# Attention part of a sandwich block on 8 cores: order of evictions, statistics and transposes changed

## The chip, the cores and the metric

The kernel runs on 8 cores of one Trainium2 chip. Each core has TensorE (matmuls, transposes), VectorE (DVE), ScalarE (ACT), GpSimd (POOL), SyncE (SP) and DMA queues. The metric is the device time of the slowest core in microseconds (us).

## The reference

The input is `Z`, 4 x 2048 x 2048 in float32. For each batch element:

```python
x = Z + layernorm(attn(layernorm(Z)))          # along the last axis
x = x + layernorm(ffn(layernorm(x)))
# attn, with X the first 256 rows and Y the rest:
scores = (B X)^T (C X);  att = relu(scores);  att[2047, 2047] = 0
X_out = X + A (X att);   Y_out = Y + r * (Y att)
# ffn, with 5632 inner features and ternary weights:
out = (silu(x Wg^T * gs) * (x Wu^T * us)) Wd^T * ds
```

## The kernel before

Core c takes batch element c // 2 and one half (1024) of its rows: 8 blocks of 128 rows ("dt"), worked on in the order `ORD = [2, 3, 0, 1, 4, 5, 6, 7]`; below, i counts places in this order. Every core also loads the first 256 rows of its batch element (`xtop`) for the scores. No core talks to another.

All instructions are put into one list per engine in the order of the Python program, and each engine works its list off in order (class `Prog`). A list entry carries the tokens that it waits for. So the order in which helpers are called sets the order on every engine.

Start: `xtop` comes in 4 pieces, statistics and normalization give `Xn` (bf16, lines 244 to 264), and the small product `gT` (lines 233 to 242) folds B and C. `V` is `gT` times `Xn`, in 4 quarters q of 512 columns (lines 369 to 384).

Scores: `score_mm(q, nt)` (line 389) makes a 128 x 512 tile from two matmuls into one of two PSUM banks `SB`, and ScalarE (nt even) or VectorE (nt odd) evicts it with a relu to `att`. There are 4 quarters of 16 tiles.

Per block i: `prep_stats` (line 272: four `bn_stats`, then small ops), `prep_scale` (288), `prep_cast` (309: x minus its mean as bf16 in `pc`, one instruction of 2048 columns), `prep_tr` (320: 16 transposes into the banks `TRB`, two evictions to `xT`; the blocks dt 0 and 1 take three small matmuls for each of 16 tiles, which mixes in `A`, and four evictions). `pc` is one buffer: the next cast waits for the last transpose of the block before. Then `t0_mm(i, q, nt)` (414): 16 matmuls with `att` for each q into one of four banks, `epi(i, q)` (428) evicts them on VectorE. `square1`, `norm_a_*`, `x1`, `square2`, `norm_b_*` (441 to 515) are the two norms behind it; `x1` writes the row block to `xr` and `spill`s it by DMA, `norm_b_ac` writes the normalized bf16 block `lc`, and `ltr(i)` (517) transposes it into `lnfT` through `TRB`. `xr` has 4 slots: `load_x(i + 3)` waits for the spill and the last reader of block i - 1.

The order around the change is written out by hand, lines 550 to 631: the four score quarters, each joined with the attention matmuls of blocks 0 and 1, the prep steps between; then blocks 0 and 1's rest; then the loop over i = 2 to 7 (line 605).

Feed-forward: `gu` (644) makes two groups of 16 matmuls and their silu and product, `down` the second product, in 10 blocks of inner features. Its first units (lines 727 to 743) run between the norms and transposes of the last two row blocks.

Of the kernel before, what the change touches and what calls it, by code (L numbers as in the profile page):

```python
# [101 lines left out]
def build_nc():  # L102
# [217 lines left out]
    def prep_tr(i):  # L320
# [4 lines left out]
        if dt >= 2:  # L325
            for g in range(2):
                bk = TRB[g]
                for k in range(8):
                    nt = g * 8 + k
                    t = pg.pe(lambda e, bk=bk, k=k, nt=nt: e.transpose(  # L330
                        bank16(bk)[:, k * P:(k + 1) * P],
                        pc[:, nt * P:(nt + 1) * P], idm[:, 0, :]),
                        [cast_tok[i], idm_ld, *tok_bank[bk]] if k == 0 else (),
                        sig=(k == 7))
# [4 lines left out]
                outs.append(ev)
        else:  # L340
            for g in range(4):
                bk = TRB[g % 2]
                for k in range(4):
                    nt = g * 4 + k
                    o = ps[:, bk, k * P:(k + 1) * P]
                    pg.pe(lambda e, o=o, nt=nt: e.matmul(
                        o, pc[:, nt * P:(nt + 1) * P], idm[:, 1, :],
                        start=True, stop=False),
                        [cast_tok[i], idm_ld, amx_t, *tok_bank[bk]]
                        if k == 0 else (), sig=False)  # L350
                    for jt in range(2):
                        t = pg.pe(lambda e, o=o, nt=nt, jt=jt: e.matmul(
                            o, Xn[:, jt, nt * P:(nt + 1) * P],
                            amixb[:, jt, dt * P:(dt + 1) * P],
                            start=False, stop=(jt == 1)),
                            sig=(k == 3 and jt == 1))
                ev = evict(("scalar", "vector")[g % 2],
                           xT[:, dt, g * 4:g * 4 + 4, :],
# [613 lines left out]
```

How the kernel before makes its waits and increments, by code:

```python
                def body(eng, ename=ename):  # L81
                    seen = {}
                    for after, fn, sem, n in self.lists[ename]:
                        for tok in after:
                            if tok is None:
                                continue
                            s, v = tok
                            if v > seen.get(s, 0):
                                eng.wait_ge(self.sems[s], v)
                                seen[s] = v
                        if fn is None:
                            continue
                        ins = fn(eng)
                        if sem is not None:
                            ins.then_inc(self.sems[sem], n)
```

## Time and profile before

| | us |
|---|---|
| median of 3 runs | 1165.25 (1162.68 to 1165.48) |
| profiled execution | 1165.04, its span 1163.5 on the slowest core (core 7) |
| TensorE busy | 1088.9 (94%) |
| VectorE busy | 409.1 (35%) |
| ScalarE busy | 220.8 (19%) |

The busy share is a mean over stages. The profiled execution cuts into an attention part, up to about 226 us, and a feed-forward part. A row of the stage view has the stretch, its length, then the busy time of TensorE's matmuls (PE), its weight loads (PEld), DVE, ACT and POOL with the number of instructions, the granted TensorE clock, the share of the DMA engines and their GB/s.

### The profile page before, as it was taken

What the parts mean: (1) busy time and instruction counts of PE and PEld (TensorE: products, weight loads), DVE (VectorE), ACT (ScalarE), POOL (GpSimd) and SP (SyncE); (2) the same over time, 40 slices, a digit from 0 to 9 for tenths busy, and PEclk for the clock granted to TensorE, in tenths of its full rate; (3) what the DMA queues carried; (4) which work ended last, traced back from release to release, by engine and by line L of the source; (5) the groups of instructions that cost most, each with busy time, mean ns of one, the idle gap of its engine ahead of it and who ended that gap; (6) DMA issues with size and microseconds to landing.
All of it is one profiled execution on the core that took longest, in us unless ns stands there. A gap on an engine that the chain in (4) does not pass through costs nothing.

```text
span 1163.5 us, 12818 instructions; the slowest of 8 cores (1155.2 to 1163.5 us)
## 1 busy us (share of the span) xinstructions
PE 1088.9 (94%) x5204; PEld 496.7 (43%) x5204; DVE 409.1 (35%) x518; ACT 220.8 (19%) x305; POOL 46.9 (4%) x92
## 2 busy tenths in 40 slices
PE   2778898999999999999999999999999999999992
PEld 0234444444444444444444444444444444444441
DVE  4444565321322233223232232322323323221398
ACT  2433565641000000000000000000000000000165
POOL 0000000001000000000001001000000000000000
PEclk9889899999999999999999999999999999999997
DMA  7400355528733643535526428228237335251255
GB/s 220 101 1 1 133 149 154 145 73 126 128 50 58 110 73 59 103 57 84 97 37 106 76 37 142 40 37 145 37 57 124 61 57 101 71 112 71 73 187 211
DMA packets 18922, 107.64 MB, mean 93 GB/s; under 512 B 2224, under 2 KB 2352, under 8 KB 9136
## 3 DMA queue, kind: packets, MB, share of 16 engines
q0 software_dynamic: 12672, 69.21, 35.1%
q1 hardware_dynamic: 5760, 36.70, 8.6%
q10 hardware_dynamic: 432, 0.91, 0.4%
q8 instruction: 42, 0.69, 0.2%
q14 instruction: 16, 0.13, 0.0%
HBM read 159.24 MB, written 16.78 MB: 151 GB/s over the span
## 4 chain that ended last, share of the span: by engine, by line
PE 82%; DVE 6%; DMA 4%; issue 4%; ACT 3%; DVEq 0%; SPq 0%; ACTq 0%
PE ps L661 26%; PE ps L650 26%; PE ps L703 23%; PE ps L420 5%; PE ps L392 2%; DMA xr<-x 2%; DVE bn L275 1%; DMA xr<-xtop 1%; DVE acc L800 1%; DMA x1sp<-xr 1%; ACT pc L311 1%; DVE acc L721 1%; DVE acc L850 1%; ACT lc L513 1%; DVE vp L432 0%
## 5 line engine op out<-in xcount | busy, mean ns | idle before, releaser
L661 PE MATMUL ps<-lnfT,wr 128*128 128x512 bf16 x1408 | 318.3, 379 | 0.0
L650 PE MATMUL ps<-lnfT,wr 128*128 128x512 bf16 x1408 | 318.3, 379 | 0.0
L703 PE MATMUL ps<-dwb,hdn 128*128 128x512 bf16 x1408 | 315.8, 379 | 0.0
L721 DVE TENSOR_TENSOR acc<-acc,ps 128x2048 f32<-128x2048 f32 x71 | 162.5, 2288 | 182.2 <-PE ps L703 182.2
L675 DVE SCALAR_TENSOR_TENSOR hdn<-ps,cpks,sg 128x512 bf16<-128x512 f32 x88 | 66.1, 751 | 427.1 <-PE ps L661 418.3
L661 PEld LDWEIGHTS ps<-lnfT,wr 128*128 128x128 bf16 x1408 | 137.5, 98 | 166.4
L703 PEld LDWEIGHTS ps<-dwb,hdn 128*128 128x128 bf16 x1408 | 137.5, 98 | 166.4
L650 PEld LDWEIGHTS ps<-lnfT,wr 128*128 128x128 bf16 x1408 | 137.4, 98 | 165.9
L655 ACT ACTIVATE sg<-ps,cpks 128x512 bf16<-128x512 f32 x88 | 60.5, 687 | 773.0 <-PE ps L650 773.0
L420 PE MATMUL ps<-att,xT 128*128 128x512 bf16 x512 | 123.9, 387 | 1.8 <-DVE xT L318 1.0
L420 PEld LDWEIGHTS ps<-att,xT 128*128 128x128 bf16 x512 | 50.4, 99 | 63.2 <-issue 7.8
L392 PE MATMUL ps<-V,Xn 128*128 128x512 bf16 x128 | 41.4, 412 | 12.9 <-ACT att L400 11.2
L76 POOL DMA_DIRECT2D wr<-gu x44 | 23.5, 533 | 626.7 <-PE ps L661 508.3
L76 POOL DMA_DIRECT2D dwb<-dw x44 | 23.4, 547 | 360.5 <-PE ps L703 233.5
L402 DVE TENSOR_SCALAR att<-ps 128x512 bf16<-128x512 f32 x32 | 22.1, 691 | 35.0 <-PE ps L392 35.0
L432 DVE SCALAR_TENSOR_TENSOR vp<-ps,sS,xr 128x512 f32<-128x512 f32 x32 | 23.8, 748 | 22.6 <-PE ps L420 22.6
L392 PEld LDWEIGHTS ps<-V,Xn 128*128 128x128 bf16 x128 | 11.7, 103 | 34.5 <-issue 27.9
L719 DVE COPY acc<-ps 128x2048 f32<-128x2048 f32 x8 | 18.3, 2292 | 21.1 <-PE ps L703 21.1
L400 ACT ACTIVATE att<-ps 128x512 bf16<-128x512 f32 x32 | 19.1, 595 | 32.5 <-PE ps L392 32.5
L476 DVE SCALAR_TENSOR_TENSOR xr<-vp,rN,xr 128x2048 f32<-128x2048 f32 x8 | 18.8, 2352 | 7.6 <-ACT rN L468 7.6
L807 ACT ACTIVATE lnfT<-acc 128x2048 bf16<-128x2048 f32 (+1 forms) x11 | 15.9, 1442 | 28.2 <-DVE acc L800 28.2
L275 DVE BATCH_NORM_STATS2 bn<-xr 128x6 f32<-128x512 f32 x32 | 19.7, 681 | 3.8 <-DMA xr<-x 3.8
(82 smaller groups left out, 285.9 us busy)
## 6 DMA issues: line engine op xcount, KB each, us to landing
wr<-gu POOLq DMA_DIRECT2D x44, 1024.0 KB, 9.9
dwb<-dw POOLq DMA_DIRECT2D x44, 512.0 KB, 16.4
xr<-x SPq DMA_DIRECT2D x8, 1024.0 KB, 7.0
x1sp<-xr SPq DMA_DIRECT2D x8, 1024.0 KB, 4.5
x1r<-x1sp SPq DMA_DIRECT2D x8, 1024.0 KB, 6.8
y<-acc SPq DMA_DIRECT2D x7, 1024.0 KB, 4.9
xr<-xtop SPq DMA_DIRECT2D x4, 512.0 KB, 13.5
x1r<-dsr SPq DMA_DIRECT2D x1, 1024.0 KB, 4.8
```

The lines of the kernel that those rows point to most:

```text
L76: return self.put(eng, lambda e: e.dma_start(out, in_), after, sem, 16)
L275: t = pg.dv(lambda e, c=c: e.bn_stats(bn6[:, c, :], xr[:, sl, c * MQ:(c + 1) * MQ]), [x_ld[i], st_tok.get(i - 1)])
L392: t = pg.pe(lambda e, jt=jt: e.matmul(ps[:, bk, :], Xn[:, jt, nt * P:(nt + 1) * P], V[:, jt, q * MQ:(q + 1) * MQ], start=(jt == 0), stop=( ...
L402: r = pg.dv(lambda e: e.tensor_scalar_max(out, ps[:, bk, :], 0.0), [t])
L420: t = pg.pe(lambda e: e.matmul(ps[:, bk, :], xT[:, dt, nt, :], att[:, nt, q * MQ:(q + 1) * MQ], start=(nt == 0), stop=(nt == NT - 1)), [*x ...
L432: v_epi[(i, q)] = pg.dv(lambda e: e.scalar_tensor_tensor(vp[:, i % 2, qs], ps[:, bk, :], sS[:, dt:dt + 1], xr[:, sl, qs], ALU.mult, ALU.ad ...
L650: t = pg.pe(lambda e, ht=ht: e.matmul(ps[:, gb, :], wr[:, s, 0, ht * P:(ht + 1) * P], lnfT[:, h, ht, :], start=(ht == 0), stop=(ht == HT - ...
L655: sl_t[n] = pg.ac(lambda e: e.activation(sg[:, n % 2, :], ps[:, gb, :], AF.Silu, scale=cpk[:, C_GS + gi:C_GS + gi + 1]), [t, hd_t.get(n - ...
L661: t = pg.pe(lambda e, ht=ht: e.matmul(ps[:, ub, :], wr[:, s, 1, ht * P:(ht + 1) * P], lnfT[:, h, ht, :], start=(ht == 0), stop=(ht == HT - ...
L675: hd_t[n] = pg.dv(lambda e: e.scalar_tensor_tensor(hdn[:, hs, h * MQ:(h + 1) * MQ], ps[:, ub, :], cpk[:, C_US + gi:C_US + gi + 1], sg[:, n ...
L703: t = pg.pe(lambda e, gi=gi, li=li, hc=hc: e.matmul(ps[:, banks[hc], :], hdn[:, gi % HS, tt * P:(tt + 1) * P], dwb[:, gi % DS, hc * MQ:(hc ...
L721: acc_t[tt] = pg.dv(lambda e: e.tensor_tensor(dst, dst, src, ALU.add), [t, acc_t[tt]])
```

## The change

Work of the attention part changes place, and some instructions change their size:

- `xtop` comes in 6 pieces (1024, 512 and 512 columns of each half), the mixing matrix in a DMA of its own behind the first two x blocks, its cast inside score stage 1. `Xn` is made in quarters, one half of the rows on DVE, the other on ScalarE.
- `V` quarters are made one by one, quarter q + 1 inside score stage q.
- Scores use four banks, and one relu evicts two tiles (1024 columns). Matmuls of `t0_mm` wait for the relu of their own tile.
- `prep_stats` becomes `stats_chunk` (one `bn_stats`) and `stats_end`; `prep_cast` takes one half of the columns. `TRB` is (4, 5), shared with the scores, and a new `LNB` (6, 7) serves `ltr`. The mixed blocks use banks 4 to 7 and two evictions of 1024 columns.
- `phase(q, side, ts)` joins a score stage with attention matmuls and with side work at given pairs of tiles.
- In the loop, block i + 1 (was i + 2) is prepared: statistics chunks between the ops of the norm of block i - 1, casts behind `ltr(i - 2)`, transposes behind the matmuls of quarter 2, ahead of `norm_b` of block i - 1.
- The second feed-forward unit goes ahead of `ltr` of block 6.

```diff
-    T0B, SB, TRB = (0, 1, 2, 3), (4, 5), (6, 7)
+    T0B, SB, TRB, LNB = (0, 1, 2, 3), (4, 5, 6, 7), (4, 5), (6, 7)
...
+    XCUT = [(0, R), (R, R + MQ), (R + MQ, D)]
     xtop_ld = {}
-    for half in range(2):
-        hs = slice(half * R, (half + 1) * R)
+    for k, (lo, hi) in enumerate(XCUT):
         for jt in range(2):
-            xtop_ld[(jt, half)] = pg.dma(
-                "sync", f"xt{jt}{half}", xr[:, 2 + jt, hs],
-                t_xtop.ap()[jt * P:(jt + 1) * P, hs])
-    bc_ld = pg.dma("scalar", "bc", stg[:, :, :, :], t_bc.ap())
+            xtop_ld[(jt, k)] = pg.dma(
+                "sync", f"xt{jt}{k}", xr[:, 2 + jt, lo:hi],
+                t_xtop.ap()[jt * P:(jt + 1) * P, lo:hi])
+    bc_ld = pg.dma("scalar", "bc", stg[:, 0:2, :, :], t_bc.ap()[:, 0:2])
     idm_ld = pg.dma("scalar", "idm", idm[:, :, :], t_idm.ap())
...
+    nb = pg.dv(lambda e: e.scalar_tensor_tensor(
+        nbx[:, :], mvx[:, 1, 0:1], -1.0, rx[:, 1:2], ALU.mult, ALU.mult),
+        [mvx_t, t])
     xn_t = {}
-    for half in range(2):
-        hs = slice(half * R, (half + 1) * R)
-        for jt in range(2):
-            xn_t[(jt, half)] = pg.dv(lambda e, jt=jt, hs=hs: e.tensor_scalar(
-                Xn[:, jt, hs], xr[:, 2 + jt, hs], mvx[:, jt, 0:1],
-                rx[:, jt:jt + 1], ALU.subtract, ALU.mult), [t])
-    load_x(2, [xn_t[(1, 1)]])
-    load_x(3, [xn_t[(1, 1)]])
-
-
-    st_tok, cast_tok, s_tok, e1_tok = {}, {}, {}, {}
+    for q in range(NQ):
+        qs = slice(q * MQ, (q + 1) * MQ)
+        xn_t[(0, q)] = pg.dv(lambda e, qs=qs: e.tensor_scalar(
+            Xn[:, 0, qs], xr[:, 2, qs], mvx[:, 0, 0:1], rx[:, 0:1],
+            ALU.subtract, ALU.mult), [t])
+        xn_t[(1, q)] = pg.ac(lambda e, qs=qs: e.activation(
+            Xn[:, 1, qs], xr[:, 3, qs], AF.Identity, scale=rx[:, 1:2],
+            bias=nbx[:, :]), [nb])
+    load_x(2, [xn_t[(0, 3)]])
+    load_x(3, [xn_t[(1, 3)]])
...
+    def stats_chunk(i, c):
+        sl = xslot[i]
+        st_tok[i] = pg.dv(lambda e: e.bn_stats(
+            bn6[:, c, :], xr[:, sl, c * MQ:(c + 1) * MQ]),
+            [x_ld[i], st_tok.get(i - 1)])
+
+    def stats_end(i):
+        dt = ORD[i]
         t = pg.dv(lambda e: e.bn_aggr(
-            mv1[:, dt, :], bn6[:, :, :].rearrange("p a b -> p (a b)")), [t])
+            mv1[:, dt, :], bn6[:, :, :].rearrange("p a b -> p (a b)")),
+            [st_tok[i]])
         st_tok[i] = t
-        nm = pg.dv(lambda e: e.tensor_scalar_mul(
+        nm_tok[i] = pg.dv(lambda e: e.tensor_scalar_mul(
             nmu1[:, dt:dt + 1], mv1[:, dt, 0:1], -1.0), [t])
...
+    def prep_cast(i, half):
         dt, sl = ORD[i], xslot[i]
-        cast_tok[i] = pg.ac(lambda e: e.activation(
-            pc[:, :], xr[:, sl, :], AF.Identity, bias=nmu1[:, dt:dt + 1]),
-            [nm, *pc_free])
+        hs = slice(half * R, (half + 1) * R)
+        cast_tok[(i, half)] = pg.ac(lambda e: e.activation(
+            pc[:, hs], xr[:, sl, hs], AF.Identity, bias=nmu1[:, dt:dt + 1]),
+            [nm_tok[i], *pc_free])
...
+        for g in range(2):
+            if dt >= 2:
+                banks = (TRB[g],)
+                src = bank16(TRB[g])
+            else:
+                banks = (4 + 2 * g, 5 + 2 * g)
...
+        bk = SB[nt % 4]
...
+        out = att[:, nt - 1:nt + 1, q * MQ:(q + 1) * MQ]
+        src = ps[:, bk - 1:bk + 1, :]
+        if nt % 4 == 1:
+            r = pg.ac(lambda e: e.activation(out, src, AF.Relu), [t])
         else:
-            r = pg.dv(lambda e: e.tensor_scalar_max(out, ps[:, bk, :], 0.0),
-                      [t])
-        tok_bank[bk] = (r,)
+            r = pg.dv(lambda e: e.tensor_scalar_max(out, src, 0.0), [t])
+        tok_bank[bk - 1] = tok_bank[bk] = (r,)
...
+            [att_tok[(q, nt)], *((*xT_t[i], *tok_bank[bk]) if nt == 0 else ())],
...
+    def t0_pe(i, q):
+        for nt in range(NT):
+            t0_mm(i, q, nt)
+
+    def t0(i, q):
+        t0_pe(i, q)
+        epi(i, q)
+
...
+    def phase(q, side, ts):
+
+
+        done = {t: 0 for t in ts}
+        for nt in range(NT):
+            score_mm(q, nt)
+            if nt % 2 == 1:
+                for f in side.get(nt // 2, ()):
+                    f()
+            for t in ts:
+                i, tq, lo = t
+                if nt >= lo:
+                    upto = -(-(nt + 1 - lo) * NT // (NT - lo))
+                    for k in range(done[t], upto):
+                        t0_mm(i, tq, k)
+                    done[t] = upto
+
+    v_mm(0, (0, 1))
+    c0, c1, c2, c3 = (chunks(i) for i in range(4))
+    phase(0, {1: [c0[0], c0[1]], 2: [c0[2]], 3: [c0[3], lambda: ends(0)],
+              4: [lambda: v_mm(1, (2, 3)), lambda: prep_cast(0, 0)],
+              6: [lambda: prep_cast(0, 1)]}, [])
+    phase(1, {0: [c1[0]], 1: [lambda: prep_tr(0), c1[1]],
+              2: [amix_cast], 3: [c1[2], c1[3], lambda: ends(1)],
+              4: [lambda: v_mm(2, (2, 3)), lambda: prep_cast(1, 0)],
+              6: [lambda: prep_cast(1, 1)]}, [(0, 0, 4)])
+    phase(2, {0: [lambda: prep_tr(1), lambda: epi(0, 0)], 1: [c2[0]],
+              2: [c2[1]], 3: [lambda: v_mm(3, (3, 0)), c2[2]], 4: [c2[3]],
+              5: [lambda: ends(2), lambda: prep_cast(2, 0)],
+              6: [lambda: prep_cast(2, 1)]}, [(0, 1, 0), (1, 0, 2)])
     load_w(0, [x_ld[3]])
     load_w(1, [x_ld[3]])
-    for nt in range(NT):
-        score_mm(3, nt)
-        t0_mm(0, 2, nt)
-        t0_mm(1, 1, nt)
+    phase(3, {0: [lambda: epi(0, 1)], 1: [lambda: epi(1, 0)],
+              2: [lambda: square1(0, 0), c3[0]], 3: [c3[1]], 4: [c3[2]],
+              5: [c3[3]], 6: [lambda: ends(3)]}, [(0, 2, 0), (1, 1, 2)])
+    prep_tr(2)
+    prep_cast(3, 0)
+    prep_cast(3, 1)
     epi(0, 2)
     epi(1, 1)
     square1(1, 0)
...
-        norm_a_dv(p)
+        nxt = chunks(i + 1) if 2 < i < DT - 1 else None
+        norm_a_sum(p)
+        if nxt:
+            nxt[0]()
+            nxt[1]()
+        norm_a_var(p)
         norm_a_ac(p)
+        if nxt:
+            nxt[2]()
         x1(p)
+        if nxt:
+            nxt[3]()
+            ends(i + 1)
         square2(p)
         t0(i, 0)
-        if i + 2 < DT:
-            nm = prep_stats(i + 2)
-            prep_scale(i + 2)
         t0(i, 1)
         ltr(i - 2)
+        if nxt:
+            prep_cast(i + 1, 0)
+            prep_cast(i + 1, 1)
+        t0_pe(i, 2)
+        if i + 1 < DT:
+            prep_tr(i + 1)
         norm_b_dv(p)
-        if i + 2 < DT:
-            prep_cast(i + 2, nm)
         norm_b_ac(p)
         if i + 3 < DT:
             load_x(i + 3, [spill[p], lnf_done[p]])
         square1(i, 0)
-        t0(i, 2)
-        if i + 2 < DT:
-            prep_tr(i + 2)
+        epi(i, 2)
         t0(i, 3)
         square1(i, 1)
         if i == 5:
     norm_a_ac(last)
     x1(last)
     square2(last)
+    gu(0, 1, *units[0][1])
     ltr(last - 1)
-    gu(0, 1, *units[0][1])
     norm_b_dv(last)
     norm_b_ac(last)
     for gi, i in ((2, 4), (3, 5), (4, 6), (5, 7)):
```

## Rows read from the trace of the kernel before

**Rows 1.** Engine use by stage, core 7: stretch, length, then busy time (x instructions).
```profile
29.50:42.20 12.70, 9.54 (x33) 2.41 (x32) 5.53 (x8) 6.67 (x10) 1.21 (x2) 1.00 0.73 143
42.20:62.40 20.20, 14.78 (x65) 5.55 (x64) 9.06 (x17) 7.67 (x10) 0.00 (x0) 0.83 0.23 48
62.40:85.10 22.70, 17.36 (x82) 7.56 (x80) 10.10 (x21) 8.07 (x12) 0.00 (x0) 0.85 0.00 1
85.10:104.30 19.20, 16.82 (x113) 8.85 (x112) 9.05 (x17) 6.98 (x12) 0.00 (x0) 1.00 0.00 0
104.30:122.70 18.40, 10.84 (x80) 6.92 (x81) 9.38 (x24) 8.24 (x13) 0.00 (x0) 0.83 0.14 58
122.70:139.20 16.50, 15.15 (x83) 7.20 (x82) 10.16 (x29) 9.28 (x12) 0.00 (x0) 0.99 0.34 128
139.20:191.10 51.90, 47.28 (x288) 23.88 (x288) 31.29 (x84) 32.98 (x43) 2.12 (x4) 1.00 0.60 163
191.10:226.50 35.40, 35.37 (x192) 17.61 (x193) 15.75 (x42) 20.66 (x30) 1.59 (x3) 0.95 0.53 123
251.30:1130.00 878.70, 878.70 (x4075) 397.56 (x4073) 261.40 (x196) 80.15 (x111) 41.25 (x79) 1.00 0.45 83
```
**Rows 2.** Who waited for whom, core 7, first 260 us: total, times, longest.
```profile
PE ps L392 <- ACT att L400: 11.2, 6, 4.9
PE ps L346 <- ACT xT L317: 9.1, 2, 7.5
```
**Rows 3.** Spans and granted clock by core.
```profile
core 4: 1155.2 us, clock 0.983
core 7: 1163.5 us, clock 0.983
```
**Rows 4.** Order of time, core 7, start: start, duration, instruction, idle before it.
```profile
16.03 2.59 DVE L247 BATCH_NORM_STATS2 bnx<-xr 128x6 f32<-128x512 f32 x4 [0.24 <-DMA xr<-xtop]
...
20.14 2.98 DVE L262 TENSOR_SCALAR Xn<-xr,mvx,rx 128x1024 bf16<-128x1024 f32 x4 [0.79 <-ACT rx L256]
```
**Rows 5.** Order of time, TensorE of core 7.
```profile
29.57 1.74 PE L392 MATMUL ps<-V,Xn 128*128 128x512 bf16 x4
...
49.87 1.01 PE L392 MATMUL ps<-V,Xn 128*128 128x512 bf16 x2 [4.62 <-ACT att L400]
...
54.93 0.60 PE L392 MATMUL ps<-V,Xn 128*128 128x512 bf16 x2
...
191.13 1.62 PE L330 MATMUL ps<-idms,pc 128*128 128x128 bf16 x16 [3.58 <-ACT pc L311]
...
204.94 13.98 PE L420 MATMUL ps<-att,xT 128*128 128x512 bf16 x64
...
250.41 1.05 PE L523 MATMUL ps<-idms,lc 128*128 128x128 bf16 x16 [2.07 <-ACT lc L513]
```
**Rows 6.** Groups by line and form, core 7: busy, mean ns, idle before.
```profile
L402 DVE TENSOR_SCALAR att<-ps 128x512 bf16<-128x512 f32 x32 | 22.1, 691 | 35.0 <-PE ps L392 35.0
L275 DVE BATCH_NORM_STATS2 bn<-xr 128x6 f32<-128x512 f32 x32 | 19.7, 681 | 3.8 <-DMA xr<-x 3.8
L317 ACT COPY xT<-ps 128x1024 bf16<-128x1024 bf16 x6 | 6.0, 997 | 1.9 <-PE ps L330 1.9
L230 ACT CAST amixb<-stg 128x512 bf16<-128x512 f32 x1 | 0.6, 612 | 0.0
```
**Rows 7.** Costliest groups of the page.
```profile
L719 DVE COPY acc<-ps 128x2048 f32<-128x2048 f32 x8 | 18.3, 2292 | 21.1 <-PE ps L703 21.1
```
**Rows 8.** Order of time, ScalarE of core 7, two turns of the loop.
```profile
163.19 0.20 ACT L468 ACTIVATE rN<-lnA 128x1 f32<-128x1 f32 x1
...
169.64 2.00 ACT L311 ACTIVATE pc<-xr,nmu 128x2048 bf16<-128x2048 f32 x1 [0.78 <-DVE e L283]
...
179.48 0.20 ACT L468 ACTIVATE rN<-lnA 128x1 f32<-128x1 f32 x1
...
245.93 1.28 ACT L506 ACT_TABLE_LOAD   x1 [1.27 <-DVE vb L499]
```

More of the change, by code:

```diff
@@ L240, in build_nc @@
         g_t.append(pg.ac(lambda e, kt=kt: e.copy(
-            gT[:, kt, :], ps[:, TRB[kt], 0:J]), [t]))
-        tok_bank[TRB[kt]] = (g_t[-1],)
-    for half in range(2):
+            gT[:, kt, :], ps[:, LNB[kt], 0:J]), [t]))
+        tok_bank[LNB[kt]] = (g_t[-1],)
+    for k, (lo, hi) in enumerate(XCUT):
         for jt in range(2):
-            for c in (2 * half, 2 * half + 1):
+            for c in range(lo // MQ, hi // MQ):
                 t = pg.dv(lambda e, jt=jt, c=c: e.bn_stats(
                     bnx[:, jt, c, :], xr[:, 2 + jt, c * MQ:(c + 1) * MQ]),
-                    [xtop_ld[(jt, half)]])
+                    [xtop_ld[(jt, k)]])
     for jt in range(2):
@@ L324, in prep_tr @@
         outs = []
[L325 to L333, printed above, removed]
-                        sig=(k == 7))
-                ev = evict(("scalar", "vector")[g],
-                           xT[:, dt, g * 8:g * 8 + 8, :],
-                           bank16(bk).rearrange("p (k c) -> p k c", c=P), [t])
-                tok_bank[bk] = (ev,)
[L339 to L358, printed above, removed]
-                           ps[:, bk, :].rearrange("p (k c) -> p k c", c=P),
-                           [t])
-                tok_bank[bk] = (ev,)
-                outs.append(ev)
@@ new lines, in prep_tr @@
+        for g in range(2):
[4 more added lines that the diff above has]
+                banks = (4 + 2 * g, 5 + 2 * g)
+                src = ps[:, 4 + 2 * g:6 + 2 * g, :].rearrange(
+                    "p b c -> p (b c)")
+            for k in range(8):
+                nt = g * 8 + k
+                w = ([cast_tok[(i, g)], idm_ld,
+                      *(t for bk in banks for t in tok_bank[bk])]
+                     if k == 0 else ())
+                if dt >= 2:
+                    t = pg.pe(lambda e, src=src, k=k, nt=nt: e.transpose(
+                        src[:, k * P:(k + 1) * P],
+                        pc[:, nt * P:(nt + 1) * P], idm[:, 0, :]), w,
+                        sig=(k == 7))
+                    continue
+                o = ps[:, banks[k // 4], (k % 4) * P:(k % 4 + 1) * P]
+                pg.pe(lambda e, o=o, nt=nt: e.matmul(
+                    o, pc[:, nt * P:(nt + 1) * P], idm[:, 1, :],
+                    start=True, stop=False), [*w, amx_t[0]], sig=False)
+                for jt in range(2):
+                    t = pg.pe(lambda e, o=o, nt=nt, jt=jt: e.matmul(
+                        o, Xn[:, jt, nt * P:(nt + 1) * P],
+                        amixb[:, jt, dt * P:(dt + 1) * P],
+                        start=False, stop=(jt == 1)),
+                        sig=(k == 7 and jt == 1))
+            ev = evict(("scalar", "vector")[g],
+                       xT[:, dt, g * 8:g * 8 + 8, :],
+                       src.rearrange("p (k c) -> p k c", c=P), [t])
+            for bk in banks:
+                tok_bank[bk] = (ev,)
+            outs.append(ev)
@@ L363, in prep_tr, with v_mm @@
         pc_free[:] = [t]
-        xT_t[i] = outs[-2:]
-    nm0 = prep_stats(0)
-    prep_scale(0)
+        xT_t[i] = outs
+    amx_t = []
     v_t = {}
-    for q in range(NQ):
+    def v_mm(q, banks):
         for jt in range(2):
-            bk = T0B[(q * 2 + jt) % 4]
+            bk = banks[jt]
             for kt in range(2):
@@ L460, in norm_a_dv @@
             va[:, c], q1s[:, c], 1.0 / D, va[:, c], ALU.mult, ALU.add),
-            [a, b])
+            [va_t[i], b])
+    def norm_a_dv(i):
+        norm_a_sum(i)
+        norm_a_var(i)
     def norm_a_ac(i):
@@ L547, in load_dw @@
                            t_dw.ap()[gi * P:(gi + 1) * P, :], after)
-    for nt in range(NT):
-        score_mm(0, nt)
-    prep_tr(0)
-    nm = prep_stats(1)
-    prep_scale(1)
-    prep_cast(1, nm)
-    for nt in range(NT):
-        score_mm(1, nt)
-        t0_mm(0, 0, nt)
-    epi(0, 0)
-    prep_tr(1)
-    nm = prep_stats(2)
-    prep_cast(2, nm)
-    prep_scale(2)
-    for nt in range(NT):
-        score_mm(2, nt)
-        t0_mm(0, 1, nt)
-        t0_mm(1, 0, nt)
-    epi(0, 1)
-    epi(1, 0)
@@ L570, in build_nc, with chunks, ends, amix_cast @@
-    square1(0, 0)
-    prep_tr(2)
+    def t0_pe(i, q):
[4 more added lines that the diff above has]
+        epi(i, q)
+    def chunks(i):
+        return [lambda c=c: stats_chunk(i, c) for c in range(4)]
+    def ends(i):
+        stats_end(i)
+        prep_scale(i)
+    def amix_cast():
+        amx_t.append(pg.ac(lambda e: e.copy(
+            amixb[:, :, :], stg[:, 2, :, :]), [amx_ld]))
+    def phase(q, side, ts):
[12 more added lines that the diff above has]
+                    done[t] = upto
@@ L580, in build_nc @@
     square1(1, 0)
-    nm = prep_stats(3)
-    prep_cast(3, nm)
-    prep_scale(3)
-    def t0(i, q):
-        for nt in range(NT):
-            t0_mm(i, q, nt)
-        epi(i, q)
     t0(0, 3)
```

47 lines of the change are left out of this document (19 added, 28 removed).

## The prediction

> **What bounds the kernel now.** I read the stages first. From 251.3 to 1130.0 us TensorE is busy for all of the 878.7 us at clock 1.00, and nothing of the change runs there [rows 1]. The time to be had lies ahead of it. Matmuls stand for 0.22 us each at 512 columns (64 in 13.98 us) and 0.43 us at the half level (4 in 1.74 us) [rows 5]; a 128-column transpose takes a quarter, 0.056 us. From the first score matmul (29.57) to the first feed-forward matmul (226.5) TensorE has 128 score and 512 attention matmuls (138 us) and 16 transposes or mixing triples per block plus the transposes for the feed-forward part (16 us), 154 us in 197: 43 us are lost. The stage rows say where: 20.2 us hold 11.3 of work, 22.7 hold 14.7, 19.2 hold 16.5, 18.4 hold 9.6 [rows 1], in the second to fifth row, and the first score stage holds 6.9 in 12.7. Then I looked for who ends the waits: relu evictions 11.2 us, the longest 4.9, and copies of the transposed block 9.1, the longest 7.5 [rows 2]. Those are not slow evictions: a relu or a copy stands on its engine behind statistics (4 x 0.62 us), a 2 us cast, or the whole norm chain. Each long hole is paid again in clock: after 4.62 us idle the pairs take twice their time from 49.87 to 54.9 [rows 5], and the granted clock of three stages is 0.83 to 0.85 [rows 1]. The cores end between 1155.2 and 1163.5 us [rows 3]; the slowest sets the time.
>
> **The change, part by part** (core 7; the stage ends of before are 20.14, 29.57, 42.2, 62.5, 85.1, 104.3, 122.8, 139.2, 226.5).
>
> Start. The last pieces of the top rows shrink to 512 columns, so two statistics instead of four stand behind the last landing: 2 x 0.65 us of the 2.59 [rows 4]. The bc load drops 256 KB ahead of it, and two more DMAs are issued on SP ahead of the x loads, whose first reader comes 3 us after the normalization even before, without a wait for it. Gain 1.3 us, up to 2.3 if the last piece lands earlier; 0 on a core whose pieces came apart. I take 1.7: normalization starts at 18.4.
>
> Normalization and V. Before, all four V quarters, four normalizations, the statistics of block 0 and eight evictions stood ahead of the first score, 20.14 to 29.57, 9.4 us [rows 4, 5]. After, only quarter 0: a tiny bias op and its hand-over 0.35, ScalarE on 512 columns 0.61 [rows 6], 4 matmuls at the half level 1.7, hand-over 0.3, eviction 0.7, hand-over 0.15: 3.9 us. Gain 5.5. The other 12 V matmuls (2.6 us) come back in the score stages below.
>
> Score stage 0. Evictions take two banks. DVE: 691 ns for 512 columns [rows 6] and 2292 for 2048 [rows 7] give 1.22 us for 1024; ScalarE 1.0 (the copy of 1024 [rows 6]). Before, one bank turned every 12.7 / 8 = 1.59 us for two tiles [rows 1]: 0.43 of matmuls, 0.69 of eviction, so some 0.45 of hand-overs. A pair of banks then turns in 0.86 + 1.22 + 0.45 = 2.5 us per four tiles, against 3.2. Four turns are 10; but the first two run at the half level (3.4 each), V quarter 1 adds 0.9 and the statistics of block 0 on DVE push two evictions by about 0.5. I take 13.2, bounds 10.5 (full clock at once) and 16: loss 0.5.
>
> Score stage 1. Work: 32 + 16 + 4 matmuls and 16 transposes, 12.1 us. The transposes now use the relu's banks 4 and 5: the next score pair there waits for relu, transposes and both copies, until about 4.7 us after the stage's start with 1.7 + 0.9 done. From there 44 matmuls, 9.5 us, and the DVE work (4 relus 4.6, statistics 2.5 + 0.5, copies 1.3) has 14 us to lie in. 14.3, and 1 for evictions that come late behind two statistics and their end: 15.3 against 20.3. Gain 5.0. No hole is longer than 2 us, so I keep the clock at its full level; if it falls, 5 us are half lost: bounds 14 to 18.
>
> Score stage 2. 68 matmuls and 16 transposes, 15.6 us; transposes wait for the relu of banks 4 and 5, 1.4, copies 0.5: 17.5 against 22.6. Gain 5.1, bounds 16 and 20.
>
> Score stage 3 and the mixed block. 64 matmuls 13.8 + 0.5; then 48 small matmuls, in four banks instead of two, so that they no longer wait for an eviction half way, 2.7 + 0.2: 17.2 against 19.2. Gain 2.0. After it t0(0,3) and t0(1,2) run as 32 matmuls, 6.9 us, where before 7.5 us of waiting [rows 2] and the other mixed block lay between: 18.4 becomes 6.9. Gain 11.5. That wait was a copy standing behind norm and square of block 0; the copy of block 3 now waits behind block 1's instead, but in loop turn i = 2, with 16 matmuls of t0(2,3) not needing it. In that turn mixing costs 2.7 and 0.5 of waiting for banks 6 and 7: 14.7 + 3.2 = 17.9 against 16.5. Loss 1.5.
>
> Loop i = 3 to 7. Before, turns take 16.29 us [rows 8] for 15.6 of TensorE work, twice 19.3 or more, where the statistics wait for a load (3.8 us [rows 6]) and TensorE 3.58 us for the cast, with slow matmuls behind it [rows 5]. After, a block's statistics come one turn later relative to its load, so the load has some 10 us of slack, and the 0.78 us for which the cast waited [rows 8] go. The 16.29 are themselves the chain of ScalarE through one turn (root, norm product on DVE, square, copy, cast, second root, cast, two squares). In it the copy of the transposed block (1.0) [rows 6] leaves its place behind the cast, and the 0.78 go; in their stead the second root waits, behind the cast, for the transposes' second half 0.45, DVE's copy 0.7, three small DVE ops and hand-overs about 0.7, 1.85 together: 16.29 - 1.0 - 0.78 + 1.85 = 16.4 us (bounds 15.6, which is TensorE's, and 17.2, if nothing but the 0.78 went and the 1.85 came whole). That is above 15.6. So the cast of the next block ends 0.8 us after TensorE wants it, each turn, 1.35 in the first. Chunks of statistics between the norm's ops hide in its hand-overs. Sum from 139.2: 80.6 of work + 3.75 = 84.4 against 87.3. Gain 3.0, bounds 0 (turns of 17.2) and 6.7 (no wait).
>
> Feed-forward start. Unit 1 goes ahead of the transposes of block 6, so ScalarE and DVE see its silu ahead of a copy. The second root's table load waits for the variance [rows 8], which comes 0.3 us earlier, as DVE does unit 1's product sooner but the copy then stands ahead of the variance. Of the 2.07 us wait [rows 5] 1.8 stay. Gain 0.3, bounds 0 and 0.7.
>
> Sum: 1.7 + 5.5 - 0.5 + 5.0 + 5.1 + 2.0 + 11.5 - 1.5 + 3.0 + 0.3 = 32.1 us. The profiled execution took 1165.04 us (span 1163.5 and 1.5 around it), 0.2 below the median of the three runs. 1165.04 - 32.1 = 1132.9, so 1133 us. If every wait inside the score stages and the loop but the bank turns went, it would be 1128.
>
> **Rivals.**
> A. Clock. Stages 0 and 1 run with a gap in every turn, now with V and transposes between them. For it: in three stages the clock was 0.83 [rows 1]. Against it: the first score stage of before, with 6.9 us of work in 12.7 and a gap at each pair, stood at 1.00, and slow matmuls stand behind idle stretches of 3.6, 4.6, 4.9 and 7.5 us, of which none should be left. If it held the half level through stages 0 and 1: 36 matmuls at 0.43 are 15.5, with waits 16 (+2.8), and 52 with transposes 24 with 1 wait (+9): 1133 + 11.5 = 1144.5. The Trainium skill has this as a rule in "TensorE: Matmul & The Clock Gate", section "A second HAM failure mode: psum-queue depth-cycling": cycling through PSUM banks leaves TensorE idle so often that its clock swings. The trace of before speaks against it for this kernel by that first stage; by the rule the time would be rival A's.
> B. The loop's chain on ScalarE is longer than I have it, 17.6 us per turn: the cast of each next block, and the norm of the one before, each wait for the other's copy. For it: ScalarE is already the tighter engine there (33 of 51.9 us busy with every op in a chain [rows 1]). Four turns by 1.2, and 1 in turn 2: 1139.
> C. Side work in front of relus on DVE: statistics of 0.62 us each hold back the eviction, four banks cannot cover it, and stages 0 to 2 keep 3 us each of before's waits. For it: DVE has 9 to 10 us of work in each of these stages, which shrink to 13 to 17. 1142.
> D. Slower than before. Place: all four score stages and the blocks after them. If the gaps never let the clock up, each matmul there costs 0.21 us more; the gain of 32 is gone from 152 such matmuls on, and the score stages have 232: + 49 us, 1182. Against it: in 85.1 to 104.3 the clock is 1.00 with the same mix [rows 1].
> E. The change does no more than its start: the blocks' order shifts the waits, and the norm chain of blocks 0 and 1 still ends at the same time. 1133 + 25 = 1158. Against it: the 7.5 us wait's releaser is emitted elsewhere.
>
> **How the numbers follow.** Forecast (1129 to 1137) 0.70; A 0.07, B 0.10, C 0.08, D 0.02, E 0.03. The range 1128 to 1143 holds the forecast, B, C and the near part of A. A difference of 0.3% (3.5 us) is what can be told from none. Faster takes all but D and a little of E, 0.97; within 0.3% 0.01; slower 0.02.
>
> **What would show it.** First score matmul near 22 us; stage ends near 35, 51, 68 and 83; first feed-forward matmul near 195. No wait over 2 us of TensorE after the first V matmul, clock 1.00 in the windows from 35 on. Turns of the loop 16.2 to 16.6 us between two roots. Statistics never wait for a load of x. A transposes' wait for the cast of about 0.8 us three times. From the first feed-forward matmul on, the same length as before to 0.5 us. I am wrong if granted clock falls in the score stages, if the loop turns take over 17 us, or if a relu waits on DVE over 1.5 us.

## The result, and the profile after

The changed kernel takes 1129.34 us (median of 4, 1128.55 to 1129.96) against 1165.37; the ratio of the mean times is 0.967 with a 95% interval of 0.959 to 0.974. One of the four runs of the kernel before took 1179.27 us, counts as a fast one and pulls this ratio down; by the medians it is 0.969. Run again beside the kernel before on another chip (label e_same) it is 1128.93, ratio 0.969 (0.968 to 0.970). So it is 36 us faster, where 32 were forecast: sign and place were right, the sum was too small by some 4 us, and the time lies at the low edge of the range.

Spans and granted clock of the changed kernel, by core:

```profile
core 1: 1124.4 us, clock 0.993
core 6: 1127.9 us, clock 0.991
```

The cores end within 3.5 us, where they were 8.3 apart [rows 3]. Engine use by stage on core 6, the slowest, columns as in [rows 1] (length, PE, PEld, DVE, ACT, POOL, clock, DMA share, GB/s):

```profile
22.00:34.00 12.00, 10.29 (x36) 3.67 (x37) 7.07 (x12) 6.34 (x7) 1.20 (x2) 1.00 0.69 188
34.00:48.50 14.50, 12.97 (x70) 6.20 (x71) 9.58 (x15) 8.60 (x10) 0.00 (x0) 1.00 0.77 129
48.50:65.20 16.70, 15.30 (x81) 7.02 (x80) 9.68 (x18) 6.78 (x9) 0.00 (x0) 1.00 0.00 0
65.20:82.50 17.30, 16.77 (x111) 9.05 (x114) 10.61 (x19) 7.93 (x11) 0.00 (x0) 1.00 0.00 1
82.50:89.40 6.90, 6.87 (x32) 3.14 (x32) 3.99 (x12) 5.00 (x8) 0.00 (x0) 1.00 0.01 2
89.40:106.80 17.40, 17.27 (x126) 9.85 (x128) 9.11 (x21) 10.06 (x13) 0.00 (x0) 1.00 0.52 182
106.80:189.90 83.10, 80.66 (x470) 40.74 (x479) 51.25 (x138) 56.47 (x77) 3.19 (x6) 1.00 0.64 152
```

Set against [rows 1]: the clock column is 1.00 throughout, where three stages had 0.83 to 0.85 (for the first matmuls of the first row the column is no guide, as said below), and the same work of DVE (9 to 10 us a stage) now lies in stages of 14 to 17 us instead of 19 to 23. What is left of TensorE's waits after the first V matmul:

```profile
PE ps L400 <- DVE att L414: 2.2, 3, 1.3
PE ps L350 <- ACT pc L322: 1.9, 5, 0.4
PE ps L542 <- ACT lc L532: 1.8, 1, 1.8
PE ps L350 <- ACT att L412: 1.3, 1, 1.3
PE ps L400 <- ACT xT L328: 0.8, 1, 0.8
```

The 11.2 and 9.1 us of [rows 2] are gone, no hole is over 1.8 us, and no load of x is waited for. In order of time on TensorE: first V matmul, first score, first attention matmul behind the first mixed block, first feed-forward matmul:

```profile
19.27 1.87 PE L382 MATMUL ps<-Xn,gT 128*128 128x512 bf16 x4 [9.90 <-DVE Xn L267]
22.08 4.74 PE L400 MATMUL ps<-V,Xn 128*128 128x512 bf16 x12 [0.94 <-DVE V L329]
...
82.53 17.21 PE L431 MATMUL ps<-att,xT 128*128 128x512 bf16 x78
...
189.91 3.62 PE L697 MATMUL ps<-lnfT,wr 128*128 128x512 bf16 x16
```

The first 4 V matmuls take 1.87 us, the half level as in the row of four in [rows 5]; the first 12 scores take 4.74, where the full level gives 2.6 and the half level 5.2, so most of them run at the half level too. The profile's clock column says 1.00 there all the same, in this kernel and in the kernel before: for these matmuls only the durations show the level. (In e_best below, where matmuls ran at the full level before them, it shows 0.74.)

### The profile page after: what moved, and what is told of

It is laid out like the page before. It is cut to its first block, busy times and chain, and to the rows that moved or that the text cites. A ratio compares the mean times of both kernels' runs of the same rounds, so it can differ in the third digit from the quotient of the medians.

```text
span 1127.9 us, 12633 instructions; the slowest of 8 cores (1124.4 to 1127.9 us)
## 1 busy us (share of the span) xinstructions
PE 1072.3 (95%) x5101; PEld 495.4 (44%) x5204; DVE 405.0 (36%) x501; ACT 222.3 (20%) x299; POOL 47.0 (4%) x92
## 4 chain that ended last, share of the span: by engine, by line
PE 85%; DVE 6%; ACT 4%; issue 4%; DMA 1%; SPq 0%; DVEq 0%; ACTq 0%
PE ps L697 27%; PE ps L708 27%; PE ps L750 24%; PE ps L431 5%; PE ps L400 2%; DVE acc L847 1%; DMA xr<-xtop 1%; ACT lc L532 1%; DVE xr L495 1%; DVE acc L897 1%; ACT pc L322 1%; DVE acc L768 1%; ACT lc L455 1%; DVE bn L282 0%; PE ps L350 0%
## 5 line engine op out<-in xcount | busy, mean ns | idle before, releaser
L431 PE MATMUL ps<-att,xT 128*128 128x512 bf16 x498 | 118.4, 379 | 0.9
L400 PE MATMUL ps<-V,Xn 128*128 128x512 bf16 x124 | 37.0, 398 | 4.6 <-DVE att L414 2.2
L414 DVE TENSOR_SCALAR att<-ps 128x1024 bf16<-128x1024 f32 x16 | 19.6, 1223 | 17.6 <-PE ps L400 17.5
L412 ACT ACTIVATE att<-ps 128x1024 bf16<-128x1024 f32 x16 | 16.4, 1022 | 22.5 <-PE ps L400 19.8
```

Source lines behind the costliest of these rows:

```text
L400: t = pg.pe(lambda e, jt=jt: e.matmul(ps[:, bk, :], Xn[:, jt, nt * P:(nt + 1) * P], V[:, jt, q * MQ:(q + 1) * MQ], start=(jt == 0), stop=( ...
L431: t = pg.pe(lambda e: e.matmul(ps[:, bk, :], xT[:, dt, nt, :], att[:, nt, q * MQ:(q + 1) * MQ], start=(nt == 0), stop=(nt == NT - 1)), [at ...
```

## The experiments

Beside each time stands a measure that the landing of the top rows does not disturb: from the start of the normalization (first write of `Xn`) to the first feed-forward matmul. It is 171.7 us on all eight cores of the changed kernel (171.65 to 171.78) and 200.6 to 206.4 before. It is read from one profiled execution of each kernel.

**e_lump: side work in one piece behind each score stage.**

```diff
+    phase(0, {4: [lambda: v_mm(1, (2, 3))], 7: lump(0, c0)}, [])
+    phase(1, {1: [lambda: prep_tr(0)], 2: [amix_cast],
+              4: [lambda: v_mm(2, (2, 3))], 7: lump(1, c1)}, [(0, 0, 4)])
...
```

> The changed kernel, but the statistics, their end and the two half casts of a block stand in one lump behind the last pair of tiles of a score stage (stages 0 to 3) instead of between the pairs; bank pairs, relus of two tiles, V quarters and the loop stay. Theory 1 (the place of the side work carries the gain of the score stages): behind each of stages 0 to 2 DVE has 3.1 us and ScalarE 2.1 us more ahead of the next relus and transposes, TensorE stands 3 to 4 us at each boundary and runs at the half level behind some of them: 1139 to 1146 us, granted clock below 0.95 in two score stages. Theory 2 (four banks and relus of two tiles carry it, side work is covered wherever it stands): 1131 to 1134 us, clock 1.00.

1149.9 us, ratio 0.987 (0.986 to 0.989). Theory 1, and 4 us above its range. Waits of TensorE and two stages on core 7:

```profile
PE ps L350 <- ACT att L412: 11.5, 2, 6.4
PE ps L400 <- ACT att L412: 4.4, 2, 4.2
```
```profile
36.00:52.00 16.00, 10.48 (x47) 5.08 (x48) 5.52 (x10) 7.14 (x8) 0.00 (x0) 0.68 0.63 96
52.00:72.00 20.00, 13.62 (x63) 6.55 (x62) 8.33 (x15) 6.16 (x6) 0.00 (x0) 0.83 0.00 0
```

Three holes of 4 to 6 us come back and with them a clock of 0.68 and 0.83: 20 to 23 us more up to the feed-forward part, of which the holes are 16. The four banks and the two-bank relus were all there. The kernel before has its statistics and casts in one piece behind a score stage as well. So with four banks given, 21 of the 36 us hang on where the statistics of four blocks (3.1 us each on DVE) and three casts (2.1 us each on ScalarE) stand in their queues.

**e_oldloop: the loop of before behind the new score stages** (statistics of i + 2 behind `t0(i, 0)`, casts behind `norm_b_dv`, transposes behind `t0(i, 2)`, `prep_tr(3)` behind `t0(1, 2)`).

> The changed score stages with the loop of before: statistics of block i + 2 behind the first attention matmuls of block i, casts behind the variance of the second norm, transposes behind quarter 2, and the mixed block 3 ahead of the loop. Theory 1 (what the loop gains is the slack of the x loads, one turn more): DVE waits for a load of x again (2 to 5 us a core), TensorE for the cast, and the time from the normalization's start to the first feed-forward matmul differs by over 3 us between cores (in the changed kernel by 0.2): 1134 to 1138 us. Theory 2 (the loads are in time once the attention part is dense, and the turn is bound by ScalarE either way): turns of 16.3, 1130 to 1132 us, no wait for x.

1137.34 us, ratio 0.976 (0.974 to 0.978). Theory 1. On core 2:

```profile
PE ps L350 <- ACT pc L322: 5.5, 3, 3.2
...
DVE bn L282 <- DMA xr<-x: 4.6, 2, 3.5
```

The measure is 173.0 to 179.0, 6 us apart between cores, where it was 0.1 apart. The wait for a load differs in the same way: 0.8 us on the core of 173.0, 4.6 on the core of 179.0. In the kernel before it is 0.5 us on the core with the shortest measure (200.6) and 3.8 and 4.7 on the two with the longest, so this wait, that of [rows 6], goes with most of what made the cores differ there. This run puts back several things at once (the loads' slack, the statistics in one piece, the order of cast, norm and transposes), so its 8 us are not the price of the slack alone; but e_stats1 below, which keeps the slack, has its cores within 0.3 us and no wait for a load. And the list of waits has none for the mixed block 3, although it stands at its old place.

**e_relu1: one relu per tile, four banks.**

```diff
-        out = att[:, nt - 1:nt + 1, q * MQ:(q + 1) * MQ]
-        src = ps[:, bk - 1:bk + 1, :]
-        if nt % 4 == 1:
+        out = att[:, nt, q * MQ:(q + 1) * MQ]
+        src = ps[:, bk, :]
+        if nt % 2 == 0:
```

> The changed kernel with one relu per tile (even tiles ScalarE, odd VectorE), four score banks kept. Theory 1 (four banks and the side work's place are what counts; an eviction of two banks saves one fixed cost in two): DVE has 16 x 0.08 = 1.3 us more over four stages, only stage 0 is bound by it, and there finer turns even help: 1128.5 to 1131 us. Theory 2 (two-bank relus carry part of the gain, since TensorE waits for half as many hand-overs): 1133 to 1137 us.

1126.44 us, ratio 0.967 (0.966 to 0.969); 168.8 to 169.1 on the measure, so 2.6 us better than the changed kernel: better than either theory. Waits on core 0:

```profile
PE ps L400 <- DVE att L412: 0.5, 1, 0.5
...
PE ps L350 <- ACT att L410: 0.2, 1, 0.2
```

The changed kernel has 2.2 and 1.3 in these two rows. A relu of two tiles starts only when the second is done and gives both banks back at its end; what it saves on DVE (2 x 0.69 against 1.22) nobody waits for.

**e_normb: the second norm ahead of the next block's transposes.**

```diff
-        if i + 1 < DT:
-            prep_tr(i + 1)
         norm_b_dv(p)
         norm_b_ac(p)
+        if i + 1 < DT:
+            prep_tr(i + 1)
```

> The changed kernel with the second norm of block i - 1 ahead of the transposes of block i + 1, in every turn of the loop. Theory 1 (the turn is ScalarE's chain, in which the second root waits for the transposes and the copy): that wait of 1.15 us per turn goes, turns are TensorE's 15.7 us, but the copy on ScalarE ends about when the next block's matmuls want it: 1127 to 1130 us. Theory 2 (the copies ahead of the second norm are what keeps TensorE fed): TensorE waits 1 to 2 us per turn for the copy behind root and cast, 5 turns: 1134 to 1139 us.

1126.65 us, ratio 0.967 (0.966 to 0.969); 168.7 to 169.0 on the measure. Theory 1, a little below its range. Two roots on ScalarE of this kernel, 15.59 us apart:

```profile
129.10 0.20 ACT L487 ACTIVATE rN<-lnA 128x1 f32<-128x1 f32 x1
...
144.69 0.20 ACT L487 ACTIVATE rN<-lnA 128x1 f32<-128x1 f32 x1
```

and in the changed kernel, 16.15 apart:

```profile
131.10 0.20 ACT L487 ACTIVATE rN<-lnA 128x1 f32<-128x1 f32 x1
...
140.90 0.30 ACT L525 ACTIVATE lnB<-vb,eps_c 128x1 f32<-128x1 f32 x1 [1.14 <-DVE vb L518]
...
147.25 0.20 ACT L487 ACTIVATE rN<-lnA 128x1 f32<-128x1 f32 x1
```

The row of 1.14 is the wait that copying ahead of the second norm adds to ScalarE's chain. Without it the turn is TensorE's, and its five waits for the cast (1.9 us) are not in the list any more. That part of the change costs time, 2.8 us.

**e_same and e_stats1: the changed kernel again, and its statistics in one piece behind `t0(i, 0)`.**

> The changed kernel itself, unaltered, beside the kernel before on the chip of the next three. Both theories: 1129 to 1130 us; the time from the normalization's start to the first feed-forward matmul 171.7 us on every core, and the first start of a feed-forward matmul within 3 us between cores. It is the measure for the 2.7 us by which the relus of one tile and the second norm ahead of the transposes came out faster.

> The changed kernel with the statistics of block i + 1 in one piece behind the first attention eviction of turn i, instead of in chunks between the ops of the norm of block i - 1. Theory 1 (chunks in the norm chain are free there and of no use either: the turn is ScalarE's, and DVE has room behind the first eviction): statistics end at about the time of the square, ahead of the casts; turns 16.1 to 16.2 us, within 0.5 us of the changed kernel. Theory 2 (the chunks pay: the eviction of the transposes for the feed-forward part and the casts come later without them): turns 16.6 to 17, 1131 to 1134 us.

e_same came out as said (171.6 to 171.7 on all eight cores). e_stats1: 1132.74 us, ratio 0.972 (0.971 to 0.974), 3.8 us slower than e_same; theory 2, and my theory 1 falls. ScalarE of its core 6:

```profile
132.38 0.20 ACT L487 ACTIVATE rN<-lnA 128x1 f32<-128x1 f32 x1
138.83 2.19 ACT L322 ACTIVATE pc<-xr,nmu 128x1024 bf16<-128x1024 f32 x2 [0.78 <-DVE e L294]
149.38 0.20 ACT L487 ACTIVATE rN<-lnA 128x1 f32<-128x1 f32 x1
```

The turn is 17.0 us, and the cast waits 0.78 us for the statistics, to the hundredth as in [rows 8]. The loads have the slack of the changed kernel here, so it is the place of the statistics, ahead of the attention evictions, that removed this wait. The run moves them and joins them in one edit; one piece at the early place was not run, so what the cutting alone is worth is not shown.

**e_warm and e_start: the start.**

```diff
+    for k in range(NWARM):   # 64; bank 0 is not read before V overwrites it
+        pg.pe(lambda e: e.matmul(ps[:, 0, 0:J], bcb[:, 1, 0, 0:P],
+            bcb[:, 0, 0, :], start=True, stop=True), [bc_t], sig=False)
```
```diff
-    XCUT = [(0, R), (R, R + MQ), (R + MQ, D)]
+    XCUT = [(0, R), (R, D)]
```

> The changed kernel with 64 more matmuls of 256 columns between the product of B and C and the first V matmul, whose results nobody reads; they fill the time in which TensorE waits for the top rows. Theory 1 (the half level of the clock at the first 16 matmuls costs what the rows say): V quarter 0 takes 0.9 instead of 1.9 us, the first 12 score matmuls 2.6 instead of 4.7; score stage 0 is then bound by the turn of its banks: 171.7 becomes 169.5 to 170, 1127 to 1128 us. Theory 2 (stage 0 is bound by evictions and statistics on DVE, whatever the clock): only V's 0.9 us, 1128.5 us or more.

> The changed kernel with the top rows in four pieces of 1024 columns and B, C and the mixing matrix in one transfer, as before. Theory 1 (the prediction's first term): statistics behind the last piece take 1.3 us longer and it lands up to 0.7 us later: the normalization starts at 18.5 to 20 us on most cores, 1130 to 1132 us. Theory 2 (the cores' landing times swamp it): within 0.5 us of the changed kernel.

e_warm: 1127.59 us, ratio 0.968 (0.966 to 0.969), 1.3 us below e_same; 169.9 to 170.1 on the measure, 1.8 us less: theory 1. On core 7 the rows show the full level for V and for the 8 scores behind it:

```profile
11.34 9.64 PE L248 MATMUL ps<-bcb 128*128 128x256 bf16 x64
20.82 1.03 PE L388 MATMUL ps<-Xn,gT 128*128 128x512 bf16 x4
22.79 1.89 PE L406 MATMUL ps<-V,Xn 128*128 128x512 bf16 x8 [0.94 <-DVE V L335]
```

On this core the fill runs on for 2.1 us behind the normalization's start, so V starts 1 us later than it could, and its measure is the longest of the eight, by 0.3 us. The first score comes only 0.1 us sooner on the others: V's eviction stands behind the pieces of `Xn` on ScalarE. So the gain is that of the scores, which run at the full level.

e_start (the edit also puts B, C and the mixing matrix into one transfer again): 1132.37, ratio 0.972 (0.970 to 0.973), 3.4 slower than e_same, 0.4 above theory 1's range; but only a part of it is theory 1's. Only three of the eight cores start the normalization at 18.5 us or later, and the mean start is 0.8 us later than in e_same (18.4 against 17.5). The measure moves by 0.1 to 0.3. The largest part, 1.7 us in the mean and 3.5 on the two slowest cores, comes behind the first feed-forward matmul, which neither theory had. There the last transposes wait 2.12 us for the cast instead of 1.8, and on five cores the 16 matmuls behind them then run slow. Core 3 of e_start, and core 6 of the changed kernel:

```profile
213.83 1.43 PE L542 MATMUL ps<-idms,lc 128*128 128x128 bf16 x16 [2.12 <-ACT lc L532]
215.05 4.96 PE L697 MATMUL ps<-lnfT,wr 128*128 128x512 bf16 x16
```
```profile
213.48 1.05 PE L542 MATMUL ps<-idms,lc 128*128 128x128 bf16 x16 [1.79 <-ACT lc L532]
214.37 3.62 PE L697 MATMUL ps<-lnfT,wr 128*128 128x512 bf16 x15
```

The granted clock of core 3 is 0.72 from 215 to 220 us, where e_same has 1.00. In the kernels in which this wait is 2.1 us (the kernel before, b_mix4, e_oldloop, e_start) 12 of the 32 cores have such slow matmuls behind it; in the eight in which it is 1.8 us, none of 64. Why the wait is 0.3 us longer in e_start is not shown: the small DVE operation ahead of the root comes 0.4 us later there.

**b_mix4: the kernel before, mixed blocks in four banks.**

```diff
-                bk = TRB[g % 2]
+                bk = (*TRB, *SB)[g]
```

> The kernel before with one edit: the four groups of a mixed block go to banks 6, 7, 4, 5 in turn instead of 6, 7, 6, 7, so that the third group does not wait for the first eviction. Theory 1 (the 7.5 us wait is one link of a longer chain: it holds back not only TensorE but norm, load and cast of the next blocks, and with the wait gone TensorE meets the late load and cast of block 4): both waits of the mixed blocks go (9.1 us and the slow matmuls behind them), the wait for the cast of block 4 grows from 1.4 to 6 us or more, gain 3 to 6 us: 1159 to 1162 us. Theory 2 (the prediction's 11.5 us term is this wait alone): 1151 to 1155 us.

1162.43 us, 4.3 below the kernel before by the medians, ratio 0.996 (0.993 to 0.998): 4 to 5 us of the 11.5. Theory 1. On core 6 both waits of the mixed blocks are gone, and TensorE meets the next one:

```profile
132.77 1.86 PE L330 MATMUL ps<-idms,pc 128*128 128x128 bf16 x16 [5.47 <-ACT pc L311]
```

In the kernel before (core 7) that row had 1.36 us of wait:

```profile
139.21 1.05 PE L330 MATMUL ps<-idms,pc 128*128 128x128 bf16 x16 [1.36 <-ACT pc L311]
```

The cores stay 7 us apart on the measure (195.3 to 202.1).

**e_vfirst and e_ltrlate: V ahead of all scores; the fourth feed-forward unit ahead of the last transposes.**

```diff
-    v_mm(0, (0, 1))
+    for q, bb in enumerate(((0, 1), (2, 3), (0, 1), (2, 3))):
+        v_mm(q, bb)
...
-    ltr(last)
     gu(0, 3, *units[0][3])
+    ltr(last)
```

> The changed kernel with all four quarters of V made ahead of the first score stage, evictions two on ScalarE and two on DVE more ahead of the first relu, the rest as it is. Theory 1 (V quarter by quarter gives its time because TensorE has idle time in the score stages that the 12 matmuls fill, and because they run there at the full level): the first score starts 5 us later, the stages are 2.6 us shorter in work; 2 to 4 us slower, 1131 to 1133 us. Theory 2 (the slow matmuls come in any order, and stage 0 is bound by evictions): the clock is up earlier in stage 0, within 1.5 us of the changed kernel.

> The changed kernel with the fourth feed-forward unit ahead of the transposes of the last block. Theory 1: the wait of 1.8 us goes and nothing takes its place: 1127 us, 1.8 less than the changed kernel. Theory 2 (the later copies of the transposed block hold back the fifth unit): less than 1 us.

e_vfirst: 1127.86 us, ratio 0.966 (0.962 to 0.970); 169.6 to 171.1. Theory 2: not slower at all, rather 0.6 to 2.1 us faster on the measure.

```profile
19.46 6.19 PE L382 MATMUL ps<-Xn,gT 128*128 128x512 bf16 x16 [8.82 <-DVE Xn L267]
25.48 1.89 PE L400 MATMUL ps<-V,Xn 128*128 128x512 bf16 x8
```

These are core 2's. The first score is 3.2 us later behind the normalization's start than in the changed kernel (2.0 to 3.4 on the eight cores), but at the full level: the slow matmuls are V's now (16 in 6.19 us, where the full level gives 3.5), and score stage 0 takes 9.7 us instead of 12.0. e_ltrlate: 1128.58, ratio 0.967 (0.963 to 0.970), theory 2: the 1.8 us wait becomes one of 0.9 for DVE's copy of the last block.

**e_best: what the runs point to, together.** Edits of e_relu1, e_normb, e_ltrlate and the fill with 48 matmuls.

> The changed kernel with what the runs point to together: relus of one tile, the second norm ahead of the transposes, the fourth feed-forward unit ahead of the last transposes, and 48 matmuls of 256 columns that fill TensorE's wait at the start. Theory 1 (each removes a different wait): 2.7 + 2.7 + 1.8 + 1.5 us off the changed kernel, 1120 to 1121.5 us. Theory 2 (relus of one tile at the full level of the clock are bound by evictions in stage 0, so the fill adds nothing): 1121.5 to 1123 us.

1123.51 us, ratio 0.962 (0.958 to 0.966), the fastest kernel here: 43 us below the kernel before in its own batch and 5.4 below e_same by the medians. The measure is 166.0 to 166.4. The time is 0.5 us above theory 2's range. The parts add up on the measure (171.7 - 2.6 - 2.8 = 166.3) without the fill, as theory 2 has it, but not for its reason: the rows show late scores at a low clock, and only 1.3 us of waits for relus in stage 0. On core 7:

```profile
19.57 1.02 PE L388 MATMUL ps<-Xn,gT 128*128 128x512 bf16 x4 [0.67 <-DVE Xn L273]
22.26 5.73 PE L406 MATMUL ps<-V,Xn 128*128 128x512 bf16 x18 [1.67 <-ACT V L334]
```

V is ready early, and its eviction on ScalarE stands behind four pieces of `Xn`; the 18 scores behind it take 5.73 us, where the full level gives 3.9; on the other seven cores 18 or 20 scores take 5.4 to 7.3. The stretch has a granted clock of 0.74:

```profile
22.00:28.50 6.50, 5.78 (x19) 2.20 (x20) 3.36 (x6) 2.81 (x6) 0.00 (x0) 0.74 0.87 268
```

So what the fill had won was lost again at the start of stage 0. That the wait for V's eviction did it is not shown: with 48 matmuls the fill also ends too early, and TensorE waits 0.67 us ahead of V on this core and up to 2.8 on others, against 0 to 1.0 in e_warm with 64. A fill of 64 in this kernel, or its measure without a fill, was not run.

## Why the prediction was 4 us short, and which of its steps failed

Profiled execution: 1165.04 to 1129.47, 35.6 us. By its steps (stage lengths, forecast and measured on the slowest cores):

| step | forecast | measured |
|---|---|---|
| normalization starts | 18.4 | 18.1 |
| to the first score | 3.9 | 3.95 |
| score stage 0 | 13.2 | 12.0 |
| score stage 1 | 15.3 | 14.5 |
| score stage 2 | 17.5 | 16.7 |
| stage 3 and the mixed block | 17.2 | 17.3 |
| t0(0,3), t0(1,2) | 6.9 | 6.9 |
| to the end of mixed block 3 | 17.9 | 17.4 |
| loop i = 2 end to 7 | 84.4 | 83.1 |
| wait for the last block | 1.8 | 1.79 |

The first feed-forward matmul came at 189.9, forecast 194.7. From there to the end it took 938.0 us on core 6 against 936.9 on core 7 before; the eight cores of the changed kernel lie between 936.6 and 938.0, part of it the wait for the last stores to `y` (3.3 us in all on core 6, 1.9 on core 0); so this is spread of the end, and 3.5 us of surplus stay.

The step that failed is the size of three terms, all taken too large: score stages 0 to 2 (46.0 us forecast, 43.2 measured), the loop (84.4 and 83.1) and the turn with mixed block 3 (17.9 and 17.4).

- Stage 0: the sum added V's 0.9 us and 0.5 us of pushed evictions to four turns of the banks. Measured, the V matmuls at 28.95 us stand between scores without a wait, and the stage's two waits for relus are 0.31 and 1.25 us; so V ran where TensorE would have waited (an estimate from these rows).
- Stages 1 and 2: 1 us for late evictions and 0.5 us for copies were allowed for. Stage 1's waits are 0.6 and 0.8 us, stage 2's one of 1.27, and none for a copy.
- Mixed block 3: the 0.5 us of waiting for banks 6 and 7 did not come.
- The loop: its turn was put at 16.4 and is 16.15. The second root's wait was not the cause, for it came longer than forecast: 2.04 us lie between the cast and the root (a copy of 1.0 on ScalarE, then the 1.14), where the sum had 1.85, and the cast in two halves takes 0.2 more. What the sum had at nothing is a wait that goes with the copy: before, ScalarE's second square waited for an attention eviction behind that copy, after the change it follows the first square.

```profile
177.32 1.06 ACT L444 ACTIVATE lc<-vp 128x1024 bf16<-128x1024 f32 x1 [0.81 <-DVE vp L432]
```
```profile
145.08 1.06 ACT L455 ACTIVATE lc<-vp 128x1024 bf16<-128x1024 f32 x1
```

The first row is the kernel before (core 7), the second the changed one (core 6); copy and wait together leave 1.6 us there, where 1.0 was counted: 16.29 - 0.78 + 0.2 + 2.04 - 1.6 = 16.15. So TensorE waits five times 0.4 us for the cast, not three times 0.8 and once 1.35. The place of the bound, ScalarE's chain with the second root behind the copies, was right, and e_normb shows it by removing it.

Three reasons behind right numbers were wrong or incomplete. (1) The 11.5 us term was read as one wait and the other mixed block's place. b_mix4 shows that this wait by itself is worth 4 to 5, because the load and cast of block 4 come next; that the rest needs the loads' slack is argued from e_oldloop, not shown apart. (2) The cast's 0.78 us wait was said to go with the load's slack; it goes with the statistics' early place (e_stats1). (3) V quarter by quarter was credited with 5.5 us up to the first score, which came out; but V ahead of everything is no slower (e_vfirst), since the score stages are then shorter and some matmuls at the start are slow either way. And the first term, 1.7 us forecast and 2.0 measured, has luck in it: core 7 of the kernel before had the latest start of all; the mean start moved by 0.8 us (18.5 to 17.7), and e_start gives 0.8 too.

Rival A (the clock falls in the score stages) did not happen: the column says 1.00, and behind the first matmuls the durations do too. What the Trainium skill says in "TensorE: Matmul & The Clock Gate", section "A second HAM failure mode: psum-queue depth-cycling", that cycling through PSUM banks makes the clock swing, is not borne out by these stages, while e_lump shows the drop behind holes of 4 to 6 us. The prediction kept the full level because no hole would be longer than 2 us; the rows of e_start bear this out for waits of 1.8 us and show the first drops at 2.1. Rival B failed on 16.15 us a turn, C on the waits above, D and E by far. D's 232 matmuls in the score stages count V's twelve twice; the prediction's own stages have 220, and its 49 us would be 46. The sum was made for core 7, the slowest. With the load wait gone the cores' attention parts are equal, so the slowest core's span falls by 35.6 us and the mean of the eight by 33.4: what is read from the slowest core is more than most cores gain. The sign "from the first feed-forward matmul on, the same length to 0.5 us" failed by 0.6: 938.0 against 936.9.

What stays open: why the last wait for the cast is 2.1 us in some of these kernels and 1.8 in others, and why the clock falls behind the longer one on some cores only; and how the 36 us divide between the parts of the change, since taken alone each meets the next late thing.

## What to carry to other kernels

Small work in an in-order queue costs what stands behind it: spread it between the instructions that feed the bottleneck, and cost the holes with the clock they lose. Before crediting a removed wait, follow the chain to the next late thing (a load, a cast): here the single edit (b_mix4) gave less than half of the term. Wider evictions and copies ahead of a norm both looked like savings on one engine and cost TensorE 2.6 and 2.8 us: ask when the buffer comes back, not how busy the engine is.

## What the runs showed that was not expected

Relus of one tile (0.69 us on DVE) beat relus of two (1.22 us) by 2.6 us with the same four banks. Filling TensorE's wait with 64 matmuls whose results are not read gains 1.8 us alone; with 48, in e_best, it shows no gain. The spread of the cores' attention parts fell from 5.9 us to 0.1 with one turn more between a load and its first reader. A last wait of 2.1 us instead of 1.8 costs some cores 2 us more, in matmuls at a lower clock behind it.
